# Key masks written by ScalarE and low key halves made by GpSimd, in a gated cross-attention and expert kernel

## The chip, the cores and the metric

The kernel runs on one Trainium2 chip, on all 8 of its cores, each with its own eighth of the batch and with no exchange between them. The metric is the device time of the slowest core, in microseconds (us). The engines of a core are TensorE (PE; its weight loads are shown apart as PEld), VectorE (DVE), ScalarE (ACT), GpSimd (POOL) and SyncE (SP), which only issues DMAs here.

## What is computed

For each of 64 entries, 256 rows of x attend to 120 rows of a context, and the result goes through 16 experts of which each row uses two.

```python
def _L0_xattn_ref(k, q, v, mask, Wk, bk, Wq, bq, Wv, bv, Wo, bo):   # H = 16 heads of hd = 16
    kp = (k @ Wk + bk) ...; qp = (q @ Wq + bq) ...; vp = (v @ Wv + bv) ...
    att = jnp.einsum('bhqd,bhkd->bhqk', qp, kp) * (1.0 / jnp.sqrt(jnp.float32(hd)))
    m = causal[None, None, :, :] & mask[:, None, :, :]
    att = jax.nn.softmax(jnp.where(m, att, jnp.float32(-1000000000.0)), axis=-1)
    y = jnp.einsum('bhqk,bhkd->bhqd', att, vp)
    return y... @ Wo + bo
x = x + jnp.tanh(g_xattn[0]) * _L0_xattn_ref(ctx_1024, _layernorm(x), ctx_1024, mask, ...)
x = x + jnp.tanh(g_ffn[0]) * _L0_ffn_ref(_layernorm(x), w_router, w_fc, w_gate, w_proj)   # top 2 of 16 experts
```

x is 64 x 256 x 256, the context 64 x 120 x 256, all float32.

## The kernel before, in words

Each core has 8 entries (B = 8) of 256 rows (T) in two tiles of 128 (t = 0, 1). The program has one queue of instructions for each engine, written out by hand; engines wait for each other through counters. A `Steps` object gives names to the values of a counter: `upto("max3", b)` is the value after step "max3" of entry b. Nothing reorders the work, so the order in which each engine's `step(b)` calls its pieces is the order on the chip.

The attention loop runs b = 0 to 7. Step b does the scores of entry b, the projections of entry b + 1 and the output projection and second normalization of entry b - 1, interleaved. After it come the experts (dispatch, hidden, outputs, collect), from line 1464 on for TensorE.

Float32 precision comes from splitting: a value is a high part (rounded to the format fp32r) and a low part. For keys, `kf` holds the biased keys of an entry; ScalarE's `split_k` (L498 to L501) writes the high part khi into `kcat`, VectorE's `split_k` (L765 to L768) writes the low part klo = kf - khi beside it; TensorE's `turn_k` (L1168) waits for klo and transposes `kcat` into two banks of PSUM, `ps_score0` and `ps_score1`. ScalarE's and VectorE's `turn_k` copy them into `kbd`, the block-diagonal keys.

The softmax subtracts a row maximum that is computed first. `maxima(b, units)` on TensorE (L1192 to L1212) does, for units u = 0 to 7 (u = 4t + quad, four heads each), one mask matmul (L1206: a large multiple of the identity times `maskneg`, start=True, 480 columns of bf16) and two key products that add to it (L1210, 240 columns each). The bank is `ps_max[u % 2]`, so unit u waits until VectorE has reduced unit u - 2. VectorE's `maxima` (L733 to L741) reduces each unit to four maxima, written to `shiftq`. After unit 7 TensorE transposes `shiftq` (`shifts`, L1214), ScalarE copies the result to `shiftT`, and `scores` (L1222 on, banks `score_banks[u % 4]`, that is `ps_score0`, `ps_score1`, `ps_max0`, `ps_max1`) computes the shifted scores that ScalarE exponentiates (L519). `maskneg` is made by GpSimd two entries ahead (`mask_rows`, L343), from `allow` (`allowed`, L331, which waits for the mask's DMA).

TensorE's order in step b (L1402 to L1441): maxima 0, 1; turn_inputs(b+1) (L1137); heads_turned(b-1) (L1258); maxima 2, 3; project_kv(b+1) (L1154); maxima 4, 5; turn_heads(b-1) (L1265, waits for VectorE's y1); project_q(b+1, 0) (L1161); maxima 6, 7; attend(b-1) (L1272, waits for ScalarE's yT); shifts(b) (L1219); project_q(b+1, 1); scores(b); turn_normed(b-1) (L1282); turn_k(b+1) (L1174); values and turn_q(b+1) (L1249, L1188).

VectorE's order (L996): maxima 0, 1; low_inputs (L745); maxima 2, 3; heads_normed(b-1) (L804, L807: y0 and y1); bias_k and bias_v(b+1) (L755, L762); maxima 4 to 7; split_k(b+1) (L767); residual(b-1) (L813, and the moments of it); bias_q(b+1); rows(b+2); norm_again(b-1) (L707); split_q(b+1) (L781, L789); moments_in(b+2); turn_k(b+1) (L796, L797); norm_in(b+2) (L707).

ScalarE's order (L604): inputs_turned(b+1) (L495); the DMAs of entry b + 2; high_half(b-2) (L561, in steps 2 to 5); split_k(b+1) (L500); heads_turned(b-1) (L542: yT); shifts(b) (L514); the exponentials (L519), with split_q(b+1) (L507, a copy with a scale held in a tensor) after the second; norm_turned, turn_k, values, turn_q, split_context.

GpSimd's order (L408): allowed(b+2) (L338 to L341); scale_out(b-1) (L379, L381: waits for VectorE's moments); with_bias(b+1) (L373); scale_in(b+2) (L358, L360); low_half(b-2) (L386); mask_rows(b+2); low_context(b+2). In step 1 allowed comes after scale_out. Ahead of the loop stand scale_in(0), allowed(0), the low halves of the weights (L438, L440, L445), mask_rows(0), allowed(1) and others.

## Time and profile before

| | us |
|---|---|
| three runs | 266.28, 267.04, 268.15 |
| their median | 267.04 |
| the profiled execution | 267.55 |
| its span, from the slowest core's first instruction to its last | 265.7 |
| attention loop in it, steps 0 to 7 | 21.9 to 176.5 |

The profile shows the slowest core (core 3) of one execution. Engine rows of a timeline read: start, length, engine, line, operation, output<-inputs, shapes, x how many merged, and in brackets how long the engine sat idle before and who released it. Lengths of TensorE's instructions overlap, as they are pipelined: how long one takes in a stream is read from one start to the next.

### The profile page before, as it was taken

What the parts mean: (1) busy time and instruction counts of PE and PEld (TensorE: products, weight loads), DVE (VectorE), ACT (ScalarE), POOL (GpSimd) and SP (SyncE); (2) the same over time, 40 slices, a digit from 0 to 9 for tenths busy, and PEclk for the clock granted to TensorE, in tenths of its full rate; (3) what the DMA queues carried; (4) which work ended last, traced back from release to release, by engine and by line L of the source; (5) the groups of instructions that cost most, each with busy time, mean ns of one, the idle gap of its engine ahead of it and who ended that gap; (6) DMA issues with size and microseconds to landing.
All of it is one profiled execution on the core that took longest, in us unless ns stands there. A gap on an engine that the chain in (4) does not pass through costs nothing. (4 is left out here: it accounts for less than half of the span.)

```text
span 265.7 us, 5276 instructions; the slowest of 8 cores (258.6 to 265.7 us)
## 1 busy us (share of the span) xinstructions
PE 241.9 (91%) x2035; PEld 198.8 (75%) x2035; DVE 206.8 (78%) x471; ACT 130.8 (49%) x263; POOL 97.3 (37%) x143
## 2 busy tenths in 40 slices
PE   5848799989999999999998998999999898996994
PEld 1636688968988978978976986878987577972773
DVE  2298979879899899897899897655678894953755
ACT  2345185386395495485493393474243452144310
POOL 5294444045146246244244030100133088673320
PEclk9976999999999999999999999999999999999799
DMA  6871266443442533002000000000000585226235
GB/s 136 137 179 28 49 169 139 128 122 54 120 131 59 136 109 65 0 0 64 5 0 1 2 0 2 0 2 0 0 2 0 150 164 135 61 57 188 65 99 197
DMA packets 24823, 19.64 MB, mean 74 GB/s; under 512 B 4192, under 2 KB 24032, under 8 KB 24800
## 3 DMA queue, kind: packets, MB, share of 16 engines
q1 hardware_dynamic: 18896, 13.42, 20.3%
q10 hardware_dynamic: 4944, 3.28, 5.9%
q0 software_dynamic: 960, 2.62, 3.9%
q8 instruction: 16, 0.26, 0.4%
q14 instruction: 7, 0.06, 0.1%
HBM read 14.60 MB, written 4.72 MB: 73 GB/s over the span
## 5 line engine op out<-in xcount | busy, mean ns | idle before, releaser
L739 DVE TENSOR_REDUCE shiftq<-ps_max 128x4 fp32r<-128x480 f32 x64 | 39.0, 651 | 5.8 <-PE ps_max L1210 5.7
L1210 PE MATMUL ps_max<-kbd,qT 128*128 128x240 f32 x128 | 33.1, 368 | 0.0
L379 POOL TENSOR_TENSOR veps<-mv,epst 128x2 f32<-128x2 f32 x8 | 1.6, 196 | 72.9 <-DVE mv L702 72.9
L1206 PE MATMUL ps_max<-maskneg,bigident 128*128 128x480 bf16 x64 | 24.4, 382 | 2.5 <-DVE shiftq L739 2.5
L1210 PEld LDWEIGHTS ps_max<-kbd,qT 128*128 128x128 f32 x128 | 25.4, 199 | 1.3 <-issue 0.3
L1387 PE MATMUL ps_out<-wp,hid 128*32 128x256 f32 x256 | 18.6, 414 | 3.9 <-DVE kcat L964 2.0
L519 ACT ACTIVATE work<-ps_score 120x512 f32<-120x512 f32 x32 | 17.6, 612 | 6.6 <-PE ps_score L1236 6.6
L1188 PEld LDWEIGHTS ps_in<-ident_r,qcat 128*128 128x128 f32 x128 | 12.7, 145 | 9.7 <-DVE qcat L789 6.3
L532 ACT CAST qT<-ps_in 128x512 fp32r<-128x512 f32 x32 | 17.5, 605 | 2.4 <-PE ps_in L1188 2.3
L1188 PE MATMUL ps_in<-ident_r,qcat 128*128 128x128 f32 x128 | 15.0, 263 | 3.5 <-DVE qcat L789 3.3
L519 ACT ACTIVATE work<-ps_max 120x512 f32<-120x512 f32 x32 | 17.7, 625 | 0.0
L1387 PEld LDWEIGHTS ps_out<-wp,hid 128*32 128x32 f32 x256 | 8.3, 115 | 12.0 <-ACT xnT L601 2.5
L1249 PE MATMUL ps_out<-work,vext 120*32 120x256 f32 x256 | 16.9, 384 | 0.0
L1235 PE MATMUL ps_score<-qT,kbd 128*120 128x256 f32 x64 | 16.3, 288 | 0.6 <-ACT shiftT L514 0.6
L1235 PE MATMUL ps_max<-qT,kbd 128*120 128x256 f32 x64 | 16.6, 293 | 0.0
L1236 PE MATMUL ps_max<-shiftT,shift 128*120 128x256 f32 x64 | 15.9, 280 | 0.0
L1236 PE MATMUL ps_score<-shiftT,shift 128*120 128x256 f32 x64 | 15.8, 280 | 0.0
L1272 PE MATMUL ps_out<-back_rows,turn_rows 128*128 128x256 f32 x64 | 15.1, 379 | 0.0
L514 ACT CAST shiftT<-ps_max 128x256 fp32r<-128x256 f32 x16 | 5.2, 376 | 19.9 <-PE ps_max L1219 19.9
L500 ACT CAST kcat<-in_rows 120x512 fp32r<-120x512 f32 x8 | 5.0, 620 | 20.3 <-DVE in_rows L755 15.1
L789 DVE SCALAR_TENSOR_TENSOR qcat<-rows_qy,qscale,qcat 128x256 fp32r<-128x256 f32 x32 | 14.3, 506 | 0.0
L707 DVE TENSOR_SCALAR turn_rows<-xin,mv,rstd 128x256 f32<-128x256 f32 x16 | 11.7, 770 | 2.5 <-POOL rstd L360 1.2
(216 smaller groups left out, 670.4 us busy)
## 6 DMA issues: line engine op xcount, KB each, us to landing
wg<-in_L_ffn_w_gate SPq DMA_DIRECT2D x4, 512.0 KB, 5.4
wf<-in_L_ffn_w_fc SPq DMA_DIRECT2D x4, 512.0 KB, 7.2
wp<-in_L_ffn_w_proj SPq DMA_DIRECT2D x4, 512.0 KB, 8.2
xin<-in_x ACTq DMA_DIRECT2D x6, 256.0 KB, 2.9
out<-x SPq DMA_DIRECT2D x5, 256.0 KB
outputs<-staged SPq DMA_DIRECT2D x2, 512.0 KB, 4.5
out<-x ACTq DMA_DIRECT2D x3, 256.0 KB
in_rows<-in_ctx ACTq DMA_DIRECT2D x6, 120.0 KB, 3.8
```

The source lines that it names most:

```text
L519: nc.scalar.activation(pT[0:S2, 2 * u:2 * u + 2, :], score_banks[u % 4][0:S2, :] .rearrange("p (h t) -> p h t", h=2), ACT.Exp).then_inc(ac ...
L532: nc.scalar.copy(qT[:, 4 * f:4 * f + 4, t * P:(t + 1) * P], ps["in"][f][:, :].rearrange("p (g t) -> p g t", g=4)).then_inc(act_a.sem, 1)
L739: V.tensor_reduce(shiftq[:, s, t, quad // 2, 4 * (quad % 2):4 * (quad % 2) + 4], ps["max"][u % 2][:, 0:4 * SP2].rearrange("p (h k) -> p h ...
L789: ins = V.scalar_tensor_tensor(qcat[:, t, :, r, :], heads(qf[:, t, :]), qscale[:, b % 2, t:t + 1], qcat[:, t, :, 0, :], ALU.mult, ALU.subt ...
L1188: ins = tr(ps["in"][f][:, g * P:(g + 1) * P].bitcast(F32R), flat(qcat[:, t])[:, (4 * f + g) * P:(4 * f + g + 1) * P], ident_r[:, :])
L1206: mm(bank[:, 0:4 * SP2].rearrange("p (h k) -> p h k", h=4), bigident[:, :], maskneg[:, s, t, :].unsqueeze(1).broadcast_to([P, 4, SP2]), st ...
L1210: ins = mm(bank[:, p * 2 * SP2:(p + 1) * 2 * SP2], qT[:, g, t * P:(t + 1) * P], kbd[:, HP * g:HP * (g + 1), :].rearrange("p h k -> p (h k) ...
L1235: mm(dst, kbd[:, h, 0:S2], qT[:, u, :], start=True, stop=False)
L1236: ins = mm(dst, shift[:, h % MH, :], shiftT[:, h // MH, :], start=False, stop=True)
L1249: ins = mm(bank[32 * j:32 * (j + 1), (g % 2) * T:(g % 2 + 1) * T], vext[:, b % 2, 4 * g + j, :], pT[0:S2, 4 * g + j, :], start=True, stop= ...
L1272: ins = mm(ps["out"][1][:, t * C:(t + 1) * C], yT[:, c, t * P:(t + 1) * P], wo[:, c, :], start=c == 0, stop=c == CC - 1)
L1387: ins = mm(ps["out"][f][j * CAP:(j + 1) * CAP, (q % 2) * C:(q % 2 + 1) * C], hid[:, e, b * CAP:(b + 1) * CAP], wp[:, e, :], start=True, st ...
```

## The change

Four edits:
- The maxima rotate over four banks, `score_banks[u % 4]`, on TensorE and VectorE; unit u waits for the reduction of unit u - 4, units 0 and 1 for ScalarE's copy out of `ps_score0` (kTa), units 2 and 3 for the exponentials 6 and 7 of the entry before.
- For entries 1 to 7 the mask of units 4 to 7 is no matmul: ScalarE writes BIG x maskneg into the bank (`masks`), between high_half(b-2) and split_k(b+1), each after VectorE's reduction of unit u - 4, and TensorE's key products of the unit wait for that and add to it. In entry 0 all eight masks stay matmuls.
- klo is made by GpSimd (`low_keys`): in step b right ahead of scale_out(b-1), in steps other than 1 after allowed(b+2); for entry 0 after allowed(0), ahead of the low halves of the weights. VectorE's split_k is gone. TensorE's turn_k waits for GpSimd, and VectorE's bias_k(b) for klo of entry b - 1.
- The key products of such a unit carry a flag that skips the program's own check of accumulation groups.

```diff
@@ -194,6 +194,7 @@
         ps = {f: [st.enter_context(nc.psum_tensor(f"ps_{f}{j}", [P, 512], F32)) for j in range(2)]
               for f in ("in", "max", "score", "out")}
         score_banks = ps["score"] + ps["max"]
+        masked = lambda b, u: b >= 1 and u >= 4
         rank_bank = (ps["in"][1], ps["score"][0])
         norm_bank = lambda b: ps["in"][0] if b < LAST else ps["out"][0]
         slot_banks = (ps["in"], ps["max"])
@@ -219,7 +220,8 @@
         gps_d = steps("gps_d", "veps rstd")
         dve_r = steps("dve_r", "any row")
         dve_n = steps("dve_n", "stats aggr")
-        dve_a = steps("dve_a", "xn xl kf klo qf qhi1 qlo0 qlo1")
+        dve_a = steps("dve_a", "xn xl kf qf qhi1 qlo0 qlo1")
+        gps_k = steps("gps_k", "klo")
         dve_k = steps("dve_k", "kTb")
         dve_v = steps("dve_v", "v")
         gps_l = steps("gps_l", "cl")
@@ -229,6 +231,7 @@
         pe_b = steps("pe_b", " ".join(f"max{u}" for u in range(8)) + " shT0 shT1")
         dve_b = steps("dve_b", " ".join(f"max{u}" for u in range(8)))
         act_b = steps("act_b", "shT0 shT1")
+        act_f = steps("act_f", " ".join(f"mask{u}" for u in range(4, 8)))
         pe_s = steps("pe_s", " ".join(f"s{u}" for u in range(8)))
         act_s = steps("act_s", " ".join(f"e{u}" for u in range(8)))
         pe_d = steps("pe_d", "pv0 pv1 yn0 yn1 yT wo x2T")
@@ -359,6 +362,12 @@
                 gp.wait_ge(gps_a.sem, gps_a.upto("veps", b))
                 nc.gpsimd.tensor_tensor(rstd[:, :], veps[:, :], power[:, :], ALU.pow).then_inc(gps_a.sem, 1)
 
+            def low_keys(b):
+
+                gp.wait_ge(act_a.sem, act_a.upto("khi", b))
+                nc.gpsimd.tensor_tensor(kcat[:, :, 2:4, :], kf[:, :].rearrange("p (h d) -> p h d", h=H).unsqueeze(2)
+                                        .broadcast_to([S2, H, 2, HD]), kcat[:, :, 0:2, :], ALU.subtract).then_inc(gps_k.sem, 1)
+
             def low_context(b):
 
                 gp.wait_ge(act_l.sem, act_l.upto("cT", b - 1))
@@ -409,6 +418,8 @@
                 prev, nxt, nxt2 = b >= 1, b + 1 < B, b + 2 < B
                 if nxt2 and b != 1:
                     allowed(b + 2)
+                if nxt:
+                    low_keys(b + 1)
                 if prev:
                     scale_out(b - 1)
                 if nxt2 and b == 1:
@@ -434,6 +445,7 @@
             scale_in(0)
             gp.wait_ge(causal_in, 16 * len(CAUSAL))
             allowed(0)
+            low_keys(0)
             gp.wait_ge(act_c.sem, act_c.upto("k_hi"))
             nc.gpsimd.tensor_tensor(wkv[:, 1, :, 0:C], staged_k, wkv[:, 0, :, 0:C], ALU.subtract).then_inc(gps_c.sem, 1)
             gp.wait_ge(act_c.sem, act_c.upto("q_hi"))
@@ -513,6 +525,15 @@
                     act.wait_ge(pe_b.sem, pe_b.upto(f"shT{f}", b))
                     nc.scalar.copy(shiftT[:, f, :], ps["max"][f][:, 0:T]).then_inc(act_b.sem, 1)
 
+            def masks(b, units):
+
+                for u in units:
+                    act.wait_ge(gps_r.sem, gps_r.upto("maskneg", b))
+                    act.wait_ge(dve_b.sem, dve_b.upto(f"max{u - 4}", b))
+                    nc.scalar.activation(score_banks[u % 4][:, 0:4 * SP2].rearrange("p (h k) -> p h k", h=4),
+                                         maskneg[:, b % 2, u // 4, :].unsqueeze(1).broadcast_to([P, 4, SP2]), ACT.Copy,
+                                         scale=BIG).then_inc(act_f.sem, 1)
+
             def exps(b, units):
                 for u in units:
                     act.wait_ge(pe_s.sem, pe_s.upto(f"s{u}", b))
@@ -612,6 +633,8 @@
                     load(b + 2)
                 if 2 <= b < GB + 2:
                     high_half(b - 2)
+                if prev and cur:
+                    masks(b, (4, 5, 6, 7))
                 if nxt:
                     split_k(b + 1)
                 if not cur:
@@ -737,7 +760,7 @@
                     t, quad = divmod(u, 4)
                     dve.wait_ge(pe_b.sem, pe_b.upto(f"max{u}", b))
                     V.tensor_reduce(shiftq[:, s, t, quad // 2, 4 * (quad % 2):4 * (quad % 2) + 4],
-                                    ps["max"][u % 2][:, 0:4 * SP2].rearrange("p (h k) -> p h k", h=4),
+                                    score_banks[u % 4][:, 0:4 * SP2].rearrange("p (h k) -> p h k", h=4),
                                     AX, ALU.max).then_inc(dve_b.sem, 1)
 
             def low_inputs(b):
@@ -748,6 +771,7 @@
             def bias_k(b):
                 if b:
                     dve.wait_ge(pe_a.sem, pe_a.upto("kv", b))
+                    dve.wait_ge(gps_k.sem, gps_k.upto("klo", b - 1))
                 else:
                     dve.wait_ge(bk_in, 16)
                     dve.wait_ge(pe_first.sem, pe_first.upto("k"))
@@ -761,11 +785,6 @@
                 bank = ps["in"][0] if b else ps["out"][1]
                 V.tensor_tensor(vext[:, b % 2, :, 0:HD], heads(bank[0:S2, C:2 * C]), heads(bvb[0:S2, :]),
                                 ALU.add).then_inc(dve_v.sem, 1)
-
-            def split_k(b):
-                dve.wait_ge(act_a.sem, act_a.upto("khi", b))
-                V.tensor_tensor(kcat[:, :, 2:4, :], heads(kf[:, :]).unsqueeze(2).broadcast_to([S2, H, 2, HD]),
-                                kcat[:, :, 0:2, :], ALU.subtract).then_inc(dve_a.sem, 1)
 
             def bias_q(b):
                 if b == 0:
@@ -1012,8 +1031,6 @@
                 if cur:
                     maxima(b, (4, 5))
                     maxima(b, (6, 7))
-                if nxt:
-                    split_k(b + 1)
                 if prev and cur:
                     residual(b - 1)
                 if nxt:
@@ -1050,7 +1067,6 @@
             V.tensor_copy(ident_r[:, :], ident[:, :])
             V.tensor_scalar(bigident[:, :], ident[:, :], BIG, None, ALU.mult).then_inc(dve_c.sem, 1)
             bias_k(0)
-            split_k(0)
             bias_q(0)
             rows(0)
             split_q(0)
@@ -1166,7 +1182,7 @@
             flat = lambda a: a.rearrange("p h r d -> p (h r d)")
 
             def turn_k(b):
-                pe.wait_ge(dve_a.sem, dve_a.upto("klo", b))
+                pe.wait_ge(gps_k.sem, gps_k.upto("klo", b))
                 for f in range(2):
                     if b >= 1:
                         pe.wait_ge(act_s.sem, act_s.upto(f"e{4 + f}", b - 1))
@@ -1196,19 +1212,25 @@
                 pe.wait_ge(dve_k.sem, dve_k.upto("kTb", b))
                 for u in units:
                     t, quad = divmod(u, 4)
-                    bank = ps["max"][u % 2]
+                    bank = score_banks[u % 4]
                     if quad == 0:
                         pe.wait_ge(act_a.sem, act_a.upto(f"qT{t}b", b))
-                    if u >= 2:
-                        pe.wait_ge(dve_b.sem, dve_b.upto(f"max{u - 2}", b))
+                    if masked(b, u):
+                        pe.wait_ge(act_f.sem, act_f.upto(f"mask{u}", b - 1))
+                    elif u >= 4:
+                        pe.wait_ge(dve_b.sem, dve_b.upto(f"max{u - 4}", b))
+                    elif u < 2:
+                        pe.wait_ge(act_a.sem, act_a.upto("kTa", b))
                     elif b >= 1:
-                        pe.wait_ge(act_s.sem, act_s.upto(f"e{6 + u}", b - 1))
-                    mm(bank[:, 0:4 * SP2].rearrange("p (h k) -> p h k", h=4), bigident[:, :],
-                       maskneg[:, s, t, :].unsqueeze(1).broadcast_to([P, 4, SP2]), start=True, stop=False)
+                        pe.wait_ge(act_s.sem, act_s.upto(f"e{u + 4}", b - 1))
+                    if not masked(b, u):
+                        mm(bank[:, 0:4 * SP2].rearrange("p (h k) -> p h k", h=4), bigident[:, :],
+                           maskneg[:, s, t, :].unsqueeze(1).broadcast_to([P, 4, SP2]), start=True, stop=False)
                     for p in range(2):
                         g = 2 * quad + p
                         ins = mm(bank[:, p * 2 * SP2:(p + 1) * 2 * SP2], qT[:, g, t * P:(t + 1) * P],
-                                 kbd[:, HP * g:HP * (g + 1), :].rearrange("p h k -> p (h k)"), start=False, stop=p == 1)
+                                 kbd[:, HP * g:HP * (g + 1), :].rearrange("p h k -> p (h k)"), start=False, stop=p == 1,
+                                 skip_group_check=masked(b, u))
                     ins.then_inc(pe_b.sem, 1)
 
             def shifts(b):
```

## Rows read from the trace of the kernel before

**Rows 1.** The page, busy time of each engine.

```profile
PE 241.9 (91%) x2035; PEld 198.8 (75%) x2035; DVE 206.8 (78%) x471; ACT 130.8 (49%) x263; POOL 97.3 (37%) x143
```

**Rows 2.** Table of stretches, step 5: us, busy us of each engine, clock, DMA.

```profile
120.96:139.91 18.95, 18.95 (x164) 16.45 (x163) 17.11 (x40) 12.38 (x27) 6.32 (x11) 1.00 0.11 24
```

**Rows 3.** Timeline of TensorE, step 5: start, length, work (instructions).

```profile
125.41 0.38 PE L1206 MATMUL ps_max<-maskneg,bigident 128*128 128x480 bf16 x1
...
125.85 0.38 PE L1206 MATMUL ps_max<-maskneg,bigident 128*128 128x480 bf16 x1
...
126.28 0.60 PE L1265 MATMUL ps_out<-ident,rows_qy 128*128 128x128 f32 x4
126.64 0.95 PE L1161 MATMUL ps_in<-wq,xnT 128*128 128x256 f32 x6
127.44 0.38 PE L1206 MATMUL ps_max<-maskneg,bigident 128*128 128x480 bf16 x1
...
128.31 1.89 PE L1272 MATMUL ps_out<-back_rows,turn_rows 128*128 128x256 f32 x8
129.85 0.65 PE L1219 MATMUL ps_max<-ident_r,shiftq 128*128 128x128 f32 x4
130.33 0.94 PE L1161 MATMUL ps_in<-wq,xnT 128*128 128x256 f32 x6
```

**Rows 4.** Timeline of VectorE, step 5.

```profile
123.77 1.22 DVE L739 TENSOR_REDUCE shiftq<-ps_max 128x4 fp32r<-128x480 f32 x2
...
125.19 0.76 DVE L807 TENSOR_TENSOR rows_qy<-ps_out,rden 128x256 f32<-128x256 f32 x2
...
128.07 1.22 DVE L739 TENSOR_REDUCE shiftq<-ps_max 128x4 fp32r<-128x480 f32 x2 [0.33 <-PE ps_max L1210]
129.21 0.68 DVE L767 TENSOR_TENSOR kcat<-in_rows,kcat 120x512 fp32r<-120x512 f32 x1
130.24 0.75 DVE L813 SCALAR_TENSOR_TENSOR x<-ps_out,tg_x,xb 128x512 f32<-128x512 f32 x1 [0.35 <-PE ps_out L1272]
```

**Rows 5.** Timeline of ScalarE, step 5.

```profile
123.93 0.62 ACT L561 CAST xh<-xn 128x512 fp32r<-128x512 f32 x1 [0.87 <-POOL cT L365]
126.31 0.62 ACT L500 CAST kcat<-in_rows 120x512 fp32r<-120x512 f32 x1 [1.76 <-DVE in_rows L755]
126.92 0.59 ACT L542 COPY turn_rows<-ps_out 128x512 f32<-128x512 f32 x1
```

**Rows 6.** ScalarE's timeline at the start; then groups of instructions.

```profile
10.82 0.62 ACT L500 CAST kcat<-in_rows 120x512 fp32r<-120x512 f32 x1
11.34 0.62 ACT L658 CAST wkv<-work 128x512 fp32r<-128x512 f32 x1
...
L1206 PE MATMUL ps_max<-maskneg,bigident 128*128 128x480 bf16 x64 | 24.4, 382 | 2.5 <-DVE shiftq L739 2.5
...
L507 ACT ACTIVATE qcat<-rows_qy,qscale 128x512 fp32r<-128x512 f32 x8 | 5.8, 725 | 2.2 <-DVE qscale L731 2.2
```

**Rows 7.** Timeline of GpSimd, step 5.

```profile
132.14 0.20 POOL L379 TENSOR_TENSOR veps<-mv,epst 128x2 f32<-128x2 f32 x1 [5.06 <-DVE mv L702]
```

**Rows 8.** The last step: TensorE's timeline, then ScalarE's.

```profile
165.94 0.65 PE L1265 MATMUL ps_out<-ident,rows_qy 128*128 128x128 f32 x4 [0.35 <-DVE rows_qy L807]
...
167.50 1.89 PE L1272 MATMUL ps_out<-back_rows,turn_rows 128*128 128x256 f32 x8
...
166.63 0.59 ACT L542 COPY turn_rows<-ps_out 128x512 f32<-128x512 f32 x1 [4.89 <-PE ps_out L1265]
```

**Rows 9.** TensorE at the start, GpSimd there and in step 0, line L781's instructions.

```profile
17.56 1.26 PE L1188 MATMUL ps_in<-ident_r,qcat 128*128 128x128 f32 x8 [3.29 <-DVE qcat L789]
...
13.28 1.27 POOL L438 TENSOR_TENSOR wkv<-work,wkv 128x512 fp32r<-128x512 f32 x1
...
35.15 1.32 POOL L373 TENSOR_TENSOR xb<-xin,biases 128x512 f32<-128x512 f32 x1
...
L781 DVE TENSOR_SCALAR qcat<-rows_qy,qscale x8: 473/476/1447, 14.6 to 155.6; 128x512 fp32r<-128x512 f32 x8
```

## The prediction, made before the change was run

> **What bounds the kernel now.** I read the page's busy shares first: TensorE is busy for 91% of the span, VectorE for 78%, ScalarE for 49%, GpSimd for 37% [rows 1]. A busy TensorE need not be at its peak, so the next view is the table of stretches. Cut at the first mask matmul of each step, a middle step (b = 5) lasts 18.95 us; TensorE is busy for all of it, the third number of the row, at a granted clock of 1.00, and VectorE for 17.11 [rows 2]. The timeline of TensorE in that step then shows pieces that start where the piece before has left off, with no wait noted [rows 3]. Steps 1 to 6 are built alike. So TensorE's order of work sets the length of a step, and VectorE is close behind.
> The question is therefore not what TensorE is rid of, but which other engine's result it meets next. Three handovers matter in step 5:
> - VectorE's y1 (the second of two at 125.19 + 0.76 = 125.95) [rows 4]; TensorE takes it at 126.28 (the transposes of L1265) [rows 3]. With 0.05 us for the handover the slack is 0.28 us.
> - ScalarE's yT, 126.92 + 0.59 = 127.51 [rows 5]; TensorE takes it at 128.31 (L1272) [rows 3]. Slack 0.8 us.
> - The last maxima, 128.07 + 1.22 = 129.29 [rows 4]; TensorE transposes them at 129.85 [rows 3]. Slack 0.5 us.
>
> **The mask matmuls.** In step 5 two mask matmuls stand 125.41 and 125.85, 0.44 us apart, with two key products between them [rows 3]. What is left without the mask is two products. The projection of L1161, six products of 256 columns, takes 127.44 - 126.64 = 0.80, 0.133 each; four transposes of 128 columns take 130.33 - 129.85 = 0.48, 0.12 each, and each has its own weight load [rows 3]. So the pair costs 0.24 to 0.27, and a mask 0.17 to 0.20. I take 0.20. The upper bound is the 0.382 that the group's mean gives for one [rows 6], which is a latency more than a pitch; the lower one is nothing, if the two products took the whole 0.44 by themselves, held up by their weight loads. Four a step, in steps 1 to 7, are 28 x 0.20 = 5.6 us of TensorE.
>
> Not all of it comes through. The two masks before L1265 are worth 0.40 us, but y1 only allows 0.28. y1 does not come earlier: it ends a VectorE chain that starts at the output product of the step before (130.24 waits for L1272) and runs on into the next step. The two masks before L1272 give their full 0.40, if yT is there. Together 0.68 us: L1272 would start at 127.63 in place of 128.31.
>
> **The masks on ScalarE.** They stand behind the cast of L561 and ahead of split_k (L500) and heads_turned (L542). ScalarE is idle for 1.76 us ahead of L500 [rows 5]. Two casts from SBUF of 512 columns start 0.52 us apart [rows 6]; 480 columns are 0.49 by that. L561 starts at 123.93, the masks at 124.45, 124.94, 125.43 and 125.92, and L500 at 126.41 in place of 126.31, so yT is ready at 126.41 + 0.52 + 0.59 = 127.52. TensorE wants it at 127.63: just in time. The mask of unit 5 is ready at 124.94 + 0.59 = 125.53 and is wanted at 125.65. The mask of unit 7 waits for the last of units 0 to 3, whose reduction ends at 123.77 + 1.22 = 124.99 [rows 4], ahead of its turn. Nothing in the rows shows ScalarE writing to PSUM, so the cost is open. The bounds: 0.49 by the casts; 0.725 by L507, the nearest activation with a copy function and a scale [rows 6], whose scale is a tensor and whose output is scattered. Below 0.49 nothing more is gained, as y1 holds. I take 0.49, as the scale here is a constant and a row of 4 x 120 is dense.
> The Trainium skill (ScalarE: Activation LUTs, section Step-by-step: what each stage is for) calls PSUM the faster destination of ScalarE. By that a mask costs no more than 0.49 and the sum stays as it is; no row here can show it.
> In steps 1, 6 and 7 ScalarE has no L561 ahead of the masks and more room.
>
> **The four banks.** In steps 1 to 5 and 7 units 2 and 3 wait for nothing today, so deeper rotation gives nothing by itself; units 4 to 7 now wait for ScalarE, which waited for VectorE before.
>
> **The low keys.** VectorE loses L767, 0.68 us, which stands at 129.21, between the last maxima and the residual of L813. But L813 then waits for L1272 (0.35 us) [rows 4]. With L1272 0.68 earlier the residual wants to start at 129.56, and the klo of before would end near 129.6 to 129.9 (the maxima of units 6 and 7, which waited 0.33 for TensorE, start earlier too). So the move is worth 0 to 0.3 us a step and mainly keeps the way clear for the 0.68. On GpSimd it costs what an addition of 512 columns costs, 1.32 us (L373) [rows 9]; GpSimd is idle for 5.06 us before the variance at 132.14 [rows 7], khi comes at about 127.0, and klo is done by 128.4. TensorE wants klo only after all scores of the step (turn_k, behind L1272, the shifts and a projection). Behind it in GpSimd's queue stands scale_out, which waits for VectorE until 132.14, so nothing is held up. Cost in steps 1 to 6: nothing.
>
> In step 0 it differs. allowed(2) waits for a DMA and ends at 35.15, where today with_bias starts [rows 9]. low_keys(1) comes first now, and with_bias moves to 36.4 to 37.7, under VectorE's L781. That instruction takes 0.476 us in the median and 1.447 at most, the latter at 14.6 while GpSimd works [rows 9]: the two engines hold each other up. VectorE comes some 1.0 us late into step 1, where idle places take up half, so step 1 yields about 0.25 and not 0.68.
> The Trainium skill (SBUF — State Buffer, section Who interferes with whom) says that VectorE and GpSimd hold one port pair by turns and that a VectorE reduction never contends for it. The reductions at 128.07 are what runs beside klo in steps 1 to 6, so by that rule nothing is lost there; the 1.447 above agrees with its first half.
>
> **The start.** low_keys(0) waits in GpSimd's queue behind allowed(0) and takes the place at 13.28 at which L438 starts today; klo(0) is ready near 14.6. TensorE waits for VectorE's query halves until 17.56 anyway [rows 9], so this is covered. The low halves of the weights move back 1.27 us and keep disturbing VectorE for longer: 0.1 us lost.
>
> **The last step.** Here TensorE already waits for y1, at 165.94. yT is ready at 166.63 + 0.59 = 167.22 and L1272 starts at 167.50 [rows 8]: 0.25 us can be had.
>
> **The sum.** Steps 2 to 6: 5 x 0.68 = 3.4; steps 0 and 1 together 0.25; step 7: 0.25; start -0.1. In all 3.8 us. After the loop everything moves as a block. The profiled execution took 267.55 us (span 265.7); it would be 263.7. The runs' median is 267.04, 0.5 below, so 263.2.
>
> **Rivals.**
> - *ScalarE slower than its casts.* At 0.61 a mask (between 0.49 and 0.725) yT is ready at 128.0 and a step gives 0.28: 5 x 0.28 + 0.4 = 1.8, less what step 1 loses, about 1.5 us: 265.5. For it: L507, and ScalarE becoming the third engine in a tight ring. Against it: the reason for L507's length is its scattered output or its scale.
> - *The ring closes the other way: slower.* ScalarE sits in front of yT with all four masks. At 0.725 apart, L500 starts at 127.35, yT is ready at 128.46, L1272 at 128.5 in place of 128.31: 0.2 us lost a step. The point from which it decides is 0.49 + 0.79/4 = 0.69 us a mask. 5 x 0.2, and 0.4 for steps 0 and 1: 268.4. For it: no row of a PSUM write. Against it: it needs L507's full length with no overlap, while all neighbouring ScalarE instructions overlap by 0.1.
> - *The mask is no cost, the change takes away nothing.* If the products took all of the 0.44, the steps give nothing, and the relief of VectorE makes up for step 0 and the start: 267.0. Against it: transposes with a load each at 0.12.
> - *More comes through.* A mask at 0.24 (products at 0.10), y1 earlier because VectorE is relieved: 0.9 a step, 5 x 0.9 + 0.9 = 5.4: 261.6. For it: VectorE has 0.68 us less to do in a ring where it is nearly bound.
>
> **How the numbers follow.** Forecast 0.58, slower ScalarE 0.18, slower than before 0.08, no cost 0.05, more 0.11. About 1%, 2.7 us, is what can be told from no change here. The forecast, with 3.8, lies beyond it, and most of its spread (0.55 of its 0.58), as do the last rival and a little of the first: faster 0.70. The rest of the first, the "no cost" one and the forecast's rest: same 0.23. Slower 0.07. The range takes in the first and the last rival and leaves out the other two: 261.2 to 266.2.
>
> **What would show it right or wrong.** In a step of 18.3 us in place of 18.95 the transposes of L1265 should start right behind y1 (TensorE waits 0.1), two units without masks should stand 0.23 to 0.26 apart, ScalarE's masks 0.49 apart, L1272 within 0.2 of yT, GpSimd's klo under VectorE's reductions, and L781 of step 0 near 1.4 us. I am wrong if the masks on ScalarE are longer than 0.6 us apart, if TensorE waits for a mask, or if klo is late for its transposes.

## The result, and the profile after

The kernel after took 265.87 us in the median of 20 runs, the kernel before 267.65 on the same chip: 1.8 us less where 3.8 were forecast. The ratio is 0.993 (0.990 to 0.995), or 2.0 us, as it compares only runs in which no die is slowed down and that are within 1.5% of their kernel's fastest. The time came out above the predicted 263.2 and inside the range, and the gain of 0.7% is below the 1% that the prediction named as the least it could tell from no change. Two later comparisons gave 0.991 (0.987 to 0.995) and 0.997 (0.993 to 1.002).

The time is the slowest core's. The profile of one execution of each kernel, all cores read in the same way, gives the steps (from first mask matmul to first mask matmul, us, means of the 8 cores; "start" is from TensorE's first query product to step 0, "last step" to the first product of the dispatch):

```
               start  s0+s1   s2     s3     s4     s5     s6     last   behind  span
before         10.81  40.31  18.93  19.16  20.81  18.96  20.77  15.85  85.90   262.7
after          11.52  39.63  18.33  18.55  20.21  18.33  20.06  16.11  86.04   259.3
```

Steps 2 to 6 gave 3.15 us, 0.60 to 0.71 each. The mean span fell by 3.4 us, the slowest core's by 2.3 (265.7 to 263.4). Step 5 as a table of stretches, on the slowest core (core 1): its 18.95 us are 18.33, still all TensorE's, and ScalarE is busy for 14.15 us in place of 12.38 [rows 2].

```profile
120.21:138.54 18.33, 18.33 (x160) 16.06 (x160) 16.42 (x39) 14.15 (x31) 7.57 (x12) 1.00 0.09 24
```

TensorE's timeline of that step:

```profile
124.65 0.66 PE L1231 MATMUL ps_score<-kbd,qT 128*128 128x240 f32 x4
125.25 0.66 PE L1287 MATMUL ps_out<-ident,rows_qy 128*128 128x128 f32 x4
125.67 0.94 PE L1177 MATMUL ps_in<-wq,xnT 128*128 128x256 f32 x6
126.45 0.61 PE L1231 MATMUL ps_max<-kbd,qT 128*128 128x240 f32 x4
126.89 1.94 PE L1294 MATMUL ps_out<-back_rows,turn_rows 128*128 128x256 f32 x8
128.48 0.64 PE L1241 MATMUL ps_max<-ident_r,shiftq 128*128 128x128 f32 x4
```

The two units of L1231 at 126.45 take 0.44 to L1294, 0.22 each; before, one unit with its mask took that [rows 3]. L1287 starts 5.04 us into the step (5.32 before) and L1294 6.68 (7.35 before) [rows 3]: 0.28 and 0.67 earlier. What holds them is seen on the other engines. VectorE's timeline:

```profile
124.44 0.76 DVE L826 TENSOR_TENSOR rows_qy<-ps_out,rden 128x256 f32<-128x256 f32 x2
...
125.78 1.21 DVE L762 TENSOR_REDUCE shiftq<-ps_score 128x4 fp32r<-128x480 f32 x2
126.91 1.21 DVE L762 TENSOR_REDUCE shiftq<-ps_max 128x4 fp32r<-128x480 f32 x2
128.87 0.75 DVE L832 SCALAR_TENSOR_TENSOR x<-ps_out,tg_x,xb 128x512 f32<-128x512 f32 x1 [0.75 <-PE ps_out L1294]
```

y1 is done at 125.20, and L1287 takes it at 125.25. Where klo stood, VectorE now idles for 0.75 us until L1294 (0.35 before [rows 4]). ScalarE's timeline:

```profile
123.19 0.62 ACT L582 CAST xh<-xn 128x512 fp32r<-128x512 f32 x1 [0.88 <-POOL cT L374]
123.71 1.06 ACT L533 ACTIVATE ps_score<-maskneg 128x480 f32<-128x480 bf16 x2
124.71 1.05 ACT L533 ACTIVATE ps_max<-maskneg 128x480 f32<-128x480 bf16 x2
125.70 0.60 ACT L512 CAST kcat<-in_rows 120x512 fp32r<-120x512 f32 x1
126.21 0.58 ACT L563 COPY turn_rows<-ps_out 128x512 f32<-128x512 f32 x1
```

Four masks in 1.99 us, 0.50 apart, nothing between them; yT is ready at 126.79, 0.10 ahead of L1294. GpSimd's klo lies under VectorE's reductions, and 3.11 us are left behind it before the variance (5.06 before [rows 7]):

```profile
126.38 1.28 POOL L368 TENSOR_TENSOR kcat<-in_rows,kcat 120x512 fp32r<-120x512 f32 x1 [0.40 <-ACT kcat L512]
130.78 0.20 POOL L388 TENSOR_TENSOR veps<-mv,epst 128x2 f32<-128x2 f32 x1 [3.11 <-DVE mv L725]
```

The reductions beside it take 1.21 us (1.22 before [rows 4]). This agrees with the Trainium skill (SBUF — State Buffer, section Who interferes with whom), by which a VectorE reduction doesn't contend with GpSimd.

Two things are new elsewhere. In the last step TensorE's timeline shows a wait of 1.38 us for y1 where there was one of 0.35 [rows 8]; on core 3 the next pieces then run at half speed:

```profile
162.36 0.66 PE L1287 MATMUL ps_out<-ident,rows_qy 128*128 128x128 f32 x4 [1.38 <-DVE rows_qy L826]
162.77 0.69 PE L1231 MATMUL ps_max<-kbd,qT 128*128 128x240 f32 x4
163.69 3.36 PE L1294 MATMUL ps_out<-back_rows,turn_rows 128*128 128x256 f32 x8 [0.23 <-ACT turn_rows L563]
166.49 1.03 PE L1241 MATMUL ps_max<-ident_r,shiftq 128*128 128x128 f32 x4
```

Core 1 has the same wait and L1294 in 1.99 us. The table of stretches of core 3 gives the granted clock as the third number from the end:

```profile
161.00:163.00 2.00, 0.64 (x6) 0.65 (x7) 2.00 (x7) 1.02 (x2) 0.00 (x0) 1.00 0.00 0
163.00:165.00 2.00, 1.77 (x9) 1.37 (x8) 1.56 (x3) 0.59 (x1) 0.00 (x0) 0.79 0.03 8
165.00:167.00 2.00, 2.00 (x7) 1.43 (x6) 0.00 (x0) 0.00 (x0) 0.00 (x0) 0.50 0.00 0
```

TensorE was busy for 0.64 of the 2 us ahead of it; then the clock is granted at 0.50, the 1.2 GHz level, for 3.4 us. The last step takes 17.14 us there and 17.40 on core 4, 15.71 or 15.72 on the other six, 15.83 to 15.85 on all cores before. And in step 0 the query split runs under GpSimd's work, in 1.62 us against a median of 0.476 [rows 9], as the timeline of VectorE and that of GpSimd (core 1) show:

```profile
37.73 1.62 DVE L800 TENSOR_SCALAR qcat<-rows_qy,qscale 128x512 fp32r<-128x512 f32 x1
```

```profile
36.50 1.29 POOL L368 TENSOR_TENSOR kcat<-in_rows,kcat 120x512 fp32r<-120x512 f32 x1
37.75 1.31 POOL L382 TENSOR_TENSOR xb<-xin,biases 128x512 f32<-128x512 f32 x1
```

### The profile page after: what moved, and what is told of

Its sections match the earlier page's. It is cut to its first block and busy times, and to the rows that moved or that the text cites. A ratio compares the mean times of both kernels' runs of the same rounds, so it can differ in the third digit from the quotient of the medians.

```text
span 263.4 us, 5284 instructions; the slowest of 8 cores (256.4 to 263.4 us)
## 1 busy us (share of the span) xinstructions
PE 236.4 (90%) x2007; PEld 195.7 (74%) x2007; DVE 200.6 (76%) x463; ACT 144.4 (55%) x291; POOL 106.2 (40%) x151
## 5 line engine op out<-in xcount | busy, mean ns | idle before, releaser
L762 DVE TENSOR_REDUCE shiftq<-ps_score 128x4 fp32r<-128x480 f32 x32 | 19.5, 649 | 2.0 <-PE ps_score L1231 1.9
L762 DVE TENSOR_REDUCE shiftq<-ps_max 128x4 fp32r<-128x480 f32 x32 | 19.4, 648 | 1.1 <-PE ps_max L1231 1.1
L1409 PE MATMUL ps_out<-wp,hid 128*32 128x256 f32 x256 | 16.4, 383 | 3.6 <-DVE kcat L983 2.0
L1294 PE MATMUL ps_out<-back_rows,turn_rows 128*128 128x256 f32 x64 | 15.4, 383 | 0.2 <-ACT turn_rows L563 0.2
L1409 PEld LDWEIGHTS ps_out<-wp,hid 128*32 128x32 f32 x256 | 7.4, 109 | 10.6 <-ACT xnT L622 2.4
L368 POOL TENSOR_TENSOR kcat<-in_rows,kcat 120x512 fp32r<-120x512 f32 x8 | 10.3, 1285 | 11.0 <-ACT kcat L512 11.0
L1231 PE MATMUL ps_score<-kbd,qT 128*128 128x240 f32 x64 | 14.1, 337 | 0.0
L1231 PE MATMUL ps_max<-kbd,qT 128*128 128x240 f32 x64 | 13.3, 324 | 0.0
```

Source lines behind the costliest of these rows:

```text
L762: V.tensor_reduce(shiftq[:, s, t, quad // 2, 4 * (quad % 2):4 * (quad % 2) + 4], score_banks[u % 4][:, 0:4 * SP2].rearrange("p (h k) -> p ...
L1231: ins = mm(bank[:, p * 2 * SP2:(p + 1) * 2 * SP2], qT[:, g, t * P:(t + 1) * P], kbd[:, HP * g:HP * (g + 1), :].rearrange("p h k -> p (h k) ...
L1294: ins = mm(ps["out"][1][:, t * C:(t + 1) * C], yT[:, c, t * P:(t + 1) * P], wo[:, c, :], start=c == 0, stop=c == CC - 1)
L1409: ins = mm(ps["out"][f][j * CAP:(j + 1) * CAP, (q % 2) * C:(q % 2 + 1) * C], hid[:, e, b * CAP:(b + 1) * CAP], wp[:, e, :], start=True, st ...
```

## The experiments

Each was timed against the kernel before on the same chip. Beside the ratio of the times stand two differences from before, in us, over the runs that the comparison uses: of the mean of the eight cores' spans (quieter, as it doesn't hang on one core), and of the slowest core's span; +- is twice the standard error.

```
               ratio (95% interval)     mean of cores   slowest core   runs
after_again    0.991 (0.987 to 0.995)   -3.1 +- 0.4     -2.6 +- 1.0    10
e_keys         1.004 (1.001 to 1.007)   +1.0 +- 0.3     +0.9 +- 0.6    10
e_masks        0.987 (0.982 to 0.991)   -3.5 +- 0.5     -3.3 +- 1.3     6
e_fill         0.990 (0.987 to 0.994)   -2.5 +- 0.6     -2.5 +- 0.9     6
e_banks        0.998 (0.995 to 1.001)   -0.4 +- 0.3     -0.4 +- 0.7    12
e_masks_fill   0.988 (0.983 to 0.993)   -3.9 +- 0.3     -2.8 +- 0.9     6
e_start        0.987 (0.980 to 0.993)   -3.9 +- 0.9     -3.8 +- 1.5     3
e_order        0.995 (0.990 to 1.000)   -2.4 +- 0.5     -1.3 +- 1.0     9
e_split4       1.005 (1.001 to 1.009)   +1.2 +- 0.5     +1.1 +- 0.7     7
e_mix          0.991 (0.986 to 0.995)   -3.1 +- 0.6     -2.9 +- 0.8    10
e_start_2      0.990 (0.985 to 0.994)   -3.5 +- 0.5     -3.3 +- 0.6     6
e_masks_2      0.988 (0.982 to 0.994)   -3.5 +- 0.6     -3.4 +- 1.2     5
after_third    0.997 (0.993 to 1.002)   -2.7 +- 0.6     -1.4 +- 1.0     7
e_start_3      0.992 (0.987 to 0.996)   -3.3 +- 0.6     -2.6 +- 1.2     6
e_fill_2       0.996 (0.991 to 1.000)   -2.9 +- 0.3     -1.8 +- 0.9     8
e_both         0.991 (0.987 to 0.994)   -3.6 +- 0.5     -2.3 +- 0.8     8
```

Lines 1 to 4, 5 to 8, 9 to 12 and 13 to 16 each ran on one chip of their own. In the expectations, D stands for the drop of the clock in the last step, S for a late start, and K for the collision in step 0.

**The parts of the change alone.** e_masks is the kernel after with klo on VectorE, where it was before; e_keys is the kernel before with klo on GpSimd; e_banks is the kernel before with the four banks. The first diff is e_masks (from the kernel after), the second e_banks (from e_masks); three dots stand for code left out.

```diff
-                if nxt:
-                    low_keys(b + 1)
...
-            low_keys(0)
...
+                if nxt:
+                    split_k(b + 1)
...
+            split_k(0)
```

```diff
-        masked = lambda b, u: b >= 1 and u >= 4
+        masked = lambda b, u: False
...
-                if prev and cur:
-                    masks(b, (4, 5, 6, 7))
```

after_again: 

> The changed kernel once more, as the yardstick of this chip. Ratio to before 0.993. Theory D (clock dip): the attention loop of every core is 4 us shorter than before, but on some of the eight cores (2 of 8 in the profile shown) the granted clock falls to 0.5 in the last step, behind TensorE's 1.4 us wait for y1, and the stretch from that step's first mask matmul to the first dispatch product takes 17.1 to 17.4 us instead of 15.7. Rival S (start): no core dips beyond chance and what is missing sits ahead of step 0, because klo(0) now waits in GpSimd's queue: step 0 begins 0.7 us later after the first query product than before.

e_masks: 

> The changed kernel with the low keys back on VectorE, where they were: four banks and ScalarE's masks alone. The prediction's step: VectorE's klo is worth 0 to 0.3 us a step. Steps 2 and 5 last 18.3 to 18.6 us (18.33 with GpSimd's keys, 18.95 before), step 0 and 1 gain the 0.3 us that GpSimd's collision costs. Ratio to before 0.990 to 0.994. Rival S: 0.7 us faster than the changed kernel, as klo(0) is early again.

e_keys: 

> The kernel before with the low keys on GpSimd alone: two banks, all masks on TensorE. TensorE sets the step, so VectorE's relief gives nothing: steps 2 to 6 within 0.05 us of before, step 1 up to 0.3 us longer by the collision in step 0; ratio 1.000 to 1.003 by theory D. Rival S: 1.003, with step 0 beginning 0.7 us later after the first query product.

e_banks: 

> The kernel before with four banks for the maxima and nothing else: all masks on TensorE, the low keys on VectorE. The prediction's step: deeper rotation gives nothing by itself. Steps 2 to 5 within 0.05 us of before, step 6 at most 0.3 us shorter, ratio 0.998 to 1.001. Theory D leaves open whether a core dips in the last step here, since the waits of TensorE there are gathered into one of about 1.0 us ahead of y1; if the gathered wait alone is enough, one or two of eight cores do.

Measured, steps as above:

```
               start  s0+s1   s2     s3     s4     s5     s6     last   behind  span
e_masks        10.86  39.34  18.33  18.55  20.22  18.33  20.05  15.88  85.74   258.5
e_keys         10.86  40.66  18.93  19.16  20.82  18.96  20.79  15.83  86.23   263.1
e_banks        10.66  39.98  18.93  19.16  20.82  18.96  20.78  15.71  86.01   262.1
```

Steps 2 to 6 of e_masks are those of the kernel after, of e_keys and e_banks those of before, to 0.02 us. So the whole gain of steps 2 to 6 comes with the masks on ScalarE (they were run only with the four banks). klo on GpSimd gives nothing there and costs elsewhere: e_keys is 1.0 us slower on the mean core. The four banks alone give 0.33 in step 0 and 0.14 in the last step, nothing in between.

**How much ScalarE has to spare.** e_split4 is e_masks with every mask in four pieces; the values written are the same.

```diff
-                    nc.scalar.activation(score_banks[u % 4][:, 0:4 * SP2]...
+                    for h in range(4):
+                        ins = nc.scalar.activation(score_banks[u % 4][:, 1 * h * SP2:1 * (h + 1) * SP2]...
+                    ins.then_inc(act_f.sem, 1)
```

e_split4: 

> e_masks (four banks, masks on ScalarE, low keys on VectorE) with each mask written in four pieces of 120 columns: ScalarE's part of the ring made longer, the same values written. If, as I argued, ScalarE sits in front of yT with all four masks and has some 0.05 us to spare now (the masks 0.50 apart, steps 2 and 5 of 18.33 us), then at a pitch of p us a mask a step takes 18.33 + 4 x (p - 0.50) - 0.05. Pieces that start 0.15 to 0.20 us apart give p = 0.6 to 0.8, so steps of 18.7 to 19.5 us, and the point where the gain over before (18.95) is gone is p = 0.67. The rival, that TensorE or VectorE limits the step and ScalarE has room, gives steps of 18.33 as they are up to p = 0.65 or so.

ScalarE's timeline of step 5 on core 0:

```profile
125.37 1.61 ACT L531 ACTIVATE ps_score<-maskneg 128x120 f32<-128x120 bf16 x8
126.93 1.60 ACT L531 ACTIVATE ps_max<-maskneg 128x120 f32<-128x120 bf16 x8
128.47 0.60 ACT L509 CAST kcat<-in_rows 120x512 fp32r<-120x512 f32 x1
128.98 0.57 ACT L562 COPY turn_rows<-ps_out 128x512 f32<-128x512 f32 x1
```

and TensorE's:

```profile
127.04 0.49 PE L1238 MATMUL ps_score<-kbd,qT 128*128 128x240 f32 x2 [0.22 <-ACT ps_score L531]
127.36 0.60 PE L1294 MATMUL ps_out<-ident,rows_qy 128*128 128x128 f32 x4
127.72 0.95 PE L1184 MATMUL ps_in<-wq,xnT 128*128 128x256 f32 x6
128.51 0.60 PE L1238 MATMUL ps_max<-kbd,qT 128*128 128x240 f32 x4
129.60 1.99 PE L1301 MATMUL ps_out<-back_rows,turn_rows 128*128 128x256 f32 x8 [0.49 <-ACT turn_rows L562]
```

Four masks take 128.47 - 125.37 = 3.10 us, 0.775 each. TensorE waits for a mask (0.22) and for yT (0.49), and yT (129.55) is taken at 129.60. The formula gives 18.33 + 4 x 0.275 - 0.05 = 19.38; the step took 19.44, 0.5 longer than before, and the kernel is slower than before. That the length follows ScalarE's pitch one to one shows that ScalarE had next to nothing to spare. Step 6 (20.06) and the last one (15.70) are as in e_masks (20.05, and 15.70 on the cores that keep their clock): there ScalarE has the room.

**The keys of step 0.** e_start is the kernel after with klo of step 0 on VectorE, e_mix with those of steps 0 and 1, e_order with klo of step 1 behind with_bias in GpSimd's queue. The first diff is e_start, the second e_order.

```diff
             allowed(0)
-            low_keys(0)
...
             bias_k(0)
+            split_k(0)
             bias_q(0)
```

```diff
-                if nxt:
+                if nxt and b:
                     low_keys(b + 1)
...
                     with_bias(b + 1)
+                if b == 0:
+                    low_keys(b + 1)
```

e_start: 

> The changed kernel with klo of entry 0 alone back on VectorE. Rival S (the cost of the key move sits in the start): ratio to before falls from 0.991 to 0.988, step 0 begins earlier after the first query product (0.5 us). Theory K (it sits in the collision of GpSimd's with_bias with VectorE in step 0): 0.991, steps 0 and 1 together 39.7 to 39.8 us as in the changed kernel.

e_order: 

> The changed kernel with low_keys(1) behind with_bias(1) in step 0, so that with_bias runs where it ran before. Theory K: VectorE's L800 of step 0 takes 0.48 to 0.8 us in place of 1.6, unless the keys now meet it in with_bias's place, as both follow one another without a gap; steps 0 and 1 together 39.3 to 39.7 us. I expect the second, as two operations of 1.3 us behind the same DMA end at the same time in either order: 39.7 us, ratio 0.991.

e_mix: 

> The kernel after, with the low keys of steps 0 and 1 on VectorE and those of steps 2 to 7 on GpSimd. If what the move costs lies at the start and in step 0, this is level with e_masks (0.987 of before, mean of the eight cores' spans 3.5 to 3.9 us below before). If it costs anything in the steps behind it, or through more work on GpSimd as such, it is level with the kernel after: 0.991 to 0.993, mean of the spans about 2.9 us below before.

e_start_2: 

> e_start once more (the kernel after, low keys of step 0 alone on VectorE), since its interval was wide. If the start holds most of the cost of the move, the mean of the spans is 3.5 us or more below before and it is level with e_masks_2 of the same call; if step 0's collision holds as much (0.3 us in steps 0 and 1, as e_keys has it), it is between the kernel after and e_masks_2: about 3.4.

e_masks_2: 

> e_masks once more, as the measure for e_mix and e_start_2: masks on ScalarE and four banks without the move of the keys. By the steps (3.15 us in steps 2 to 6, 0.9 in steps 0 and 1, 0.15 in step 7) the mean of the spans should be 3.9 to 4.2 us below before, so the time 263.3 to 263.8; if the gain in the steps is given back behind the loop, it is 3.2 or less.

The traces show where klo of step 0 hurts. VectorE's timeline at the start, core 0 of the kernel after and core 0 of e_mix:

```profile
13.13 1.17 DVE L754 TENSOR_SCALAR qscale<-anyk 128x2 f32<-128x2 f32 x1
14.34 0.77 DVE L800 TENSOR_SCALAR qcat<-rows_qy,qscale 128x512 fp32r<-128x512 f32 x1
15.16 2.31 DVE L808 SCALAR_TENSOR_TENSOR qcat<-rows_qy,qscale,qcat 128x256 fp32r<-128x256 f32 x4
```

```profile
15.55 0.17 DVE L753 TENSOR_SCALAR qscale<-anyk 128x2 f32<-128x2 f32 x1
15.76 0.71 DVE L804 TENSOR_SCALAR qcat<-rows_qy,qscale 128x512 fp32r<-128x512 f32 x1
16.57 2.26 DVE L812 SCALAR_TENSOR_TENSOR qcat<-rows_qy,qscale,qcat 128x256 fp32r<-128x256 f32 x4
```

and GpSimd's, in the same order:

```profile
10.53 1.28 POOL L368 TENSOR_TENSOR kcat<-in_rows,kcat 120x512 fp32r<-120x512 f32 x1 [0.41 <-ACT kcat L512]
11.77 1.29 POOL L450 TENSOR_TENSOR wkv<-work,wkv 128x512 fp32r<-128x512 f32 x1
13.01 1.26 POOL L452 TENSOR_TENSOR wq<-work,wq 128x512 fp32r<-128x512 f32 x1
```

```profile
12.43 1.27 POOL L449 TENSOR_TENSOR wkv<-work,wkv 128x512 fp32r<-128x512 f32 x1 [1.43 <-ACT wkv L680]
13.65 1.28 POOL L451 TENSOR_TENSOR wq<-work,wq 128x512 fp32r<-128x512 f32 x1
```

A scale of two columns takes 1.17 us in place of 0.17 while the low half of wq is made; in e_mix that half is over at 14.93. These two cores are far apart: the scale takes over 0.5 us on 29 of the 56 cores of the 7 kernels with klo of step 0 on GpSimd, and on 16 of the 88 of the 11 with it on VectorE (mean 0.60 and 0.38). From the start of the scale until the low query half is made and the next piece starts VectorE takes 4.02 us in the mean of the 56 cores and 3.52 in that of the 88; the start as a whole takes 11.13 and 10.66. So the start costs 0.5 us (+- 0.2). In time, e_start_3 and e_both are 0.6 and 0.8 us below their partners with klo on GpSimd (mean of cores, each +- 0.6 to 0.9; the table of the square is below).

klo of step 1 costs less. Steps 0 and 1 take 40.66 in e_keys, 0.35 more than before, 39.34 and 39.38 with all keys on VectorE (e_masks and e_masks_2), 39.6 to 39.8 in three profiles of the kernel after. e_order, meant to free with_bias, did not help: the split still takes 1.59 us in its step 0, as klo now runs behind with_bias, and steps 0 and 1 take 40.22. e_mix, level with the kernel after by its mean and within the error of e_masks_2 as well, tells nothing of the steps behind; the step table (18.34, 18.55, 20.22, 18.34, 20.06) does.

**The clock in the last step.** e_fill is the kernel after with four products of no use (512 columns of ones) in TensorE's wait for y1; e_masks_fill is e_masks with them, e_both e_start with them.

```diff
                 maxima(b, (4, 5))
+                if b == LAST:
+                    pe.wait_ge(act_a.sem, act_a.upto("qT1b", LAST))
+                    keep_warm(4, ps["in"][0])
                 if prev:
                     turn_heads(b - 1)
```

e_fill: 

> The changed kernel with four idle products of 512 bf16 columns (0.21 us each, into a bank that nothing reads then) in the last step, between the maxima of unit 5 and turn_heads, where TensorE waits 1.4 us for y1. Theory D: no core shows a clock under 1.0 in the last step, that stretch takes 15.7 us on all eight cores, and the median falls by 0.5 to 1.3 us against the changed kernel: ratio to before 0.988 to 0.990. Rival S: same time as the changed kernel, 0.993.

e_masks_fill: 

> Four banks, ScalarE's masks, the low keys on VectorE, and the four idle products in the last step: the version that should beat both kernels. Theory D plus a cost of the key move (K): all eight cores at 15.7 us in the last step (one of eight took 17.1 without the filling), steps 0 and 1 together 39.3 us; ratio to before 0.983 to 0.986. If neither theory holds: the 0.987 of the masks alone or the 0.991 of the changed kernel.

after_third: 

> The kernel after, a third time, as one corner of a square: low keys of step 0 on GpSimd or VectorE, TensorE's wait in the last step empty or filled. By the first two corners of it: mean of the cores' spans 2.9 to 3.1 us below before, the slowest core 2.0 to 2.6 below, a granted clock near one half for some 2 us of the last step on one or two of eight cores.

e_start_3: 

> Low keys of step 0 on VectorE, wait empty. If the start costs what the table of steps says (0.5 us), mean of the spans and slowest core are both about 0.5 below after_third; drops of the clock as often.

e_fill_2: 

> Low keys of step 0 on GpSimd, four products of no use in TensorE's wait. If the drops of the clock cost the mean 0.3 us (one core in five, 1.5 us each), the mean is 0.3 below after_third; if they also make the slowest core slower than it would be, the slowest is 0.3 to 0.6 below after_third. If they strike cores that end early, or if what sets the slowest core lies behind the loop, the slowest is the same.

e_both: 

> Both edits. If they add up: mean of the spans 0.8 us below after_third, so 3.8 below before, which is the sum that I had predicted; slowest core 0.5 to 1.0 below after_third.

TensorE's timeline of e_fill, core 0: the wait is 0.50 and the clock stays.

```profile
160.10 1.04 PE L1160 MATMUL ps_in<-ones 128*128 128x512 bf16 x4
161.64 0.66 PE L1287 MATMUL ps_out<-ident,rows_qy 128*128 128x128 f32 x4 [0.50 <-DVE rows_qy L826]
162.05 0.69 PE L1231 MATMUL ps_max<-kbd,qT 128*128 128x240 f32 x4
162.97 1.99 PE L1294 MATMUL ps_out<-back_rows,turn_rows 128*128 128x256 f32 x8 [0.23 <-ACT turn_rows L563]
```

The last step ran long (17.1 to 17.4 us) on 17 of 80 profiled cores in ten executions with the wait empty and steps of 18.33, and on none of the 32 in four with it filled (15.68 to 15.72). A rate of 17 in 80 would leave 32 clean about once in 2000, so it is hardly chance that the filled wait has none. Without e_start, e_start_3 and e_both, whose profiled executions were long ones, it is 13 of 64 against 0 of 24, once in 230. On all 17 cores the clock fell 1.4 to 1.9 us after TensorE took y1, and for 3.4 us. (The 32 cores of before, e_keys, e_banks and e_split4 were clean as well.) It is worth little: 0.2 x 1.5 us = 0.3 on the mean core. The square of the last four kernels (us from before) shows as much:

```
                              mean of cores            slowest core
klo of step 0 on         wait empty  wait filled   wait empty  wait filled
GpSimd                     -2.7        -2.9          -1.4        -1.8
VectorE                    -3.3        -3.6          -2.6        -2.3
```

In the mean both edits go the expected way (0.6 and 0.8 for the keys, 0.1 and 0.3 for the filling), the second too small for these errors; e_fill even came out 0.6 the other way against after_again. On the slowest core the filling shows nothing.

Something else is left, the cores' spread: the slowest core stands 3.35 us (+- 0.2) above the mean of its eight in all 88 runs of before, 3.45 (+- 0.25) in the 29 of e_keys, e_banks and e_split4, but 3.97 (+- 0.24) in the 78 with steps of 18.33 and the wait empty, 4.12 (+- 0.4) in the 28 with it filled. By chip the difference is uneven: 0.3, 0.9, 0.2 and 1.2 us on the four, each +- 0.5 to 0.7. The cores of one die spread more (a standard deviation of 1.1 us before, 1.7 and 1.6 after). That takes 0.6 us of the gain out of the metric, if it holds beyond these chips. In the profiles the cores of a kernel agree in each of the steps 2 to 6 to 0.1 us and differ ahead of them and behind the loop (in the kernel after 83.8 to 89.1 us behind it). Why they spread more was not found.

**Where the expectations missed.** e_masks came out better than its range (0.987 for 0.990 to 0.994), e_masks_fill worse (0.988 for 0.983 to 0.986), and so did e_order (steps 0 and 1 in 40.22 for 39.7). e_fill was to be 0.5 to 1.3 us below the kernel after and is level with it on the slowest core. e_masks_2 was to be 3.9 to 4.2 us below before in the mean and gave 3.5 (+- 0.6): the steps of e_masks add up to 0.97 + 3.15 + 0.15 - 0.3 = 4.0, of which some 0.5 did not show in either of its comparisons. e_start rests on 3 runs and says little by itself; e_start_2 and e_start_3 repeat it.

## Why the prediction was half right

The 3.8 us forecast were about twice the 1.8 to 2.0 us that came. The loop was read rightly. What failed are three terms: the start, put at 0.1 us lost, measured at 0.5; the last step, put at 0.25 us gained, which gave 0.15 and lost 0.3 to the clock; and the step from the mean core to the slowest, put at nothing, which took some 0.6.

- **What bounds the kernel, and the loop: right.** TensorE's order sets a step, y1 lets L1287 come 0.28 earlier (forecast 0.28), L1294 0.67 (0.68), a step is 18.33 (18.27). A unit without mask is 0.22 (0.24 to 0.27). Steps 2 to 6 gave 3.15 of 3.4 us; 0.05 a step is lost behind L1294, whose eight products take 1.59 to the next piece in place of 1.54.
- **The masks on ScalarE: right**, 0.50 apart for 0.49, yT just in time (0.10). The first rival and the second needed slower masks. The measured 265.87 lies nearest to the first rival's 265.5, but by chance: its slower masks did not happen. The point from which ScalarE costs more than it gives was put at 0.69 us a mask; by the formula that e_split4 bears out it is 0.67. The Trainium skill (ScalarE: Activation LUTs, section Step-by-step: what each stage is for) calls PSUM the faster destination, by its latency. Here 480 columns into PSUM are 0.50 apart, where 512 into SBUF are 0.52 [rows 6], so in a stream it was no faster per column; a single mask is 0.55 to 0.58 us long against 0.62 for the cast, so in latency the page may hold, but the two differ in columns and type as well.
- **The four banks: nearly.** Nothing in steps 1 to 6, but 0.47 us in step 0 and the last step together.
- **The low keys in steps 2 to 6: right** in the cost, which is nothing; of the gain of 0 to 0.3 us a step nothing came, and the way didn't need clearing (e_masks has the same steps). VectorE only idles longer ahead of the residual, so the rival "more comes through" had no ground.
- **The start: failed in size.** "0.1 us lost" for the weights' low halves is 0.5. The mechanism, GpSimd's additions beside VectorE's query split, was named, but its 0.1 was worked out from no row; the rows had a price (1.447 against 0.476 for L781 [rows 9]).
- **Steps 0 and 1:** forecast a gain of 0.25, measured 0.5 to 0.7. The collision came as said (L800 1.62 us, forecast 1.4), but took 0.35 us off and not all the rest. Without the keys on GpSimd the two steps give 0.97.
- **The last step: failed.** I reckoned with 0.25 of gain. It gave 0.15, which the banks alone give too, and, on one core in five, lost 1.4 to 1.7 us to the clock. TensorE's earlier arrival only made its wait for y1 longer (1.38 us), and I priced a longer wait at nothing.
- **The sum.** On the mean core: 3.15 + 0.6 + 0.15 - 0.5 - 0.3 = 3.1 for 3.8; measured 3.1 and 2.7. On the slowest core 0.6 less, 2.5, which no step of mine had: I let "everything moves as a block" stand for eight cores of which the slowest counts. The three comparisons gave 2.0, 2.6 and 1.4, 2.0 in the mean; the last 0.5 us stay open, within the errors of 1.0.

The version with the masks on ScalarE and the keys left on VectorE is 0.987 (0.982 to 0.991) and 0.988 (0.982 to 0.994) of before in its two comparisons, the lowest of its group both times. It ran beside the kernel after itself only on the first of the four chips, 0.4 us lower in the mean of cores, within the errors; that it beats it rests on e_keys and the step tables as well.

## What to carry to other kernels

When an engine is rid of work, list for each piece which result of another engine it meets next, and by how much; the piece comes earlier by the work removed or by this slack, whichever is smaller. Work moved to an engine with idle time is free only where the result isn't urgent and nothing that it holds up runs beside it: look at the first and last turns of a loop by themselves. When time is the slowest of several cores, a gain that the mean core shows need not all arrive.

## What the runs showed that I had not expected

- A wait of 1.38 us of TensorE, with 0.64 us of work in the 2 us around it, was followed by a granted clock of 0.50 (1.2 GHz) for 3.4 us, on 17 of 80 cores. The other 63 had the same wait and kept their clock, so the wait isn't the whole condition; what else decides was not found. (The 8 cores of e_split4, with the same wait, were clean too, which at this rate is chance in one case of seven.)
- A VectorE instruction of 2 columns took 1.17 us in place of 0.17 beside a GpSimd addition of 512 columns. The split of 512 columns took 1.62 in place of 0.476, 1.1 more, so what is added did not grow with the size.
- ScalarE paid 0.775 for a mask in four pieces and 0.50 in one: 0.09 us for each piece more.
